# A moved semaphore wait ahead of matmuls and additions with a register-picked operand, in two mixture-of-experts stages

### What is the reference?

```python
# L2_ffn: stage F
topk_probs, topk_idx = jax.lax.top_k(softmax(flat @ router_w.T), 2)
topk_probs = topk_probs / (topk_probs.sum(-1, keepdims=True) + 1e-09)
gates = jnp.einsum('nk,nke->ne', topk_probs, onehot(topk_idx))
h = jax.nn.silu(jnp.einsum('nc,ehc->neh', flat, w1)) * jnp.einsum('nc,ehc->neh', flat, w3)
y = jnp.einsum('neh,ech->nec', h, w2)
out = jnp.einsum('ne,nec->nc', gates, y)
...
# L3_ffn: stage H
top_vals, top_idx = jax.lax.top_k(xn @ Wr + br, 2)
w = jax.nn.softmax(top_vals, axis=-1)
for e in range(8):
    h = jax.nn.gelu(xn @ W1[e] + b1[e], approximate=False)
    y = y + (h @ W2[e] + b2[e]) * w_full[..., e, None]
```

### What was edited?

In four kinds of step the wait for the operand that the step reads (xT, hT, or the finished down matmul) no longer stands as an instruction of its own ahead of the register operations; it is attached to the first matmul or addition. The second wait of these steps (for the output buffer to be free) stays where it was. In stage H the first expert number of the step is read from its word in front of the attached wait, too. No other instruction is changed.

```diff
--- before.py
+++ after.py
@@ -2511,21 +2511,19 @@
 
         def up(t):
             e = experts.of(t, 0)
-            pe.wait_ge(self.xT_ready, t + 1)
             if t >= 1:
                 pe.wait_ge(self.h_ready, t)
             nc.tensor.matmul(self.pUp[:, 0:m.hidden], self.xT[t % 2],
                              self.w_up[:, bass.ds(e, 1), :].rearrange("p o f -> p (o f)"),
-                             start=True, stop=True).then_inc(self.up_done, 1)
+                             start=True, stop=True)._wait_ge(self.xT_ready, t + 1).then_inc(self.up_done, 1)
 
         def gate(t):
             e = experts.of(t, 2)
-            pe.wait_ge(self.xT_ready, t + 1)
             if t >= 1:
                 pe.wait_ge(self.act_ready, t)
             nc.tensor.matmul(self.pGate[:, 0:m.hidden], self.xT[t % 2],
                              self.w_gate[:, bass.ds(e, 1), :].rearrange("p o f -> p (o f)"),
-                             start=True, stop=True).then_inc(self.gate_done, 1)
+                             start=True, stop=True)._wait_ge(self.xT_ready, t + 1).then_inc(self.gate_done, 1)
 
         def turn_h(t):
             pe.wait_ge(self.act_ready, t + 1)
@@ -2540,13 +2538,14 @@
 
         def down(t):
             e = experts.of(t, 1)
-            pe.wait_ge(self.hT_ready, t + 1)
             if t >= 1:
                 pe.wait_ge(self.y_ready, t)
             for c, (f0, nf) in enumerate(m.chunks):
                 last = nc.tensor.matmul(self.pY[:, 0:D], self.hT[t % 2][0:nf, c, :],
                                         self.w_down[0:nf, bass.ds(e, 1), c, :].rearrange("p o d -> p (o d)"),
                                         start=(c == 0), stop=(c == len(m.chunks) - 1))
+                if c == 0:
+                    last._wait_ge(self.hT_ready, t + 1)
             last.then_inc(self.down_done, 1)
 
         return phases(None, turn, None, up, None, gate, None, turn_h, None, down)
@@ -2657,7 +2656,6 @@
             last.then_inc(self.turned, 1)
 
         def up(p):
-            pe.wait_ge(self.xT_ready, p + 1)
             if p >= 2:
                 pe.wait_ge(self.act_ready, p - 1)
             for i in range(2):
@@ -2665,6 +2663,8 @@
                 last = nc.tensor.matmul(self.pUp[p % 2][:, i * m.hidden:(i + 1) * m.hidden], self.xT[p % 2][:, i, :],
                                         self.w_up[:, bass.ds(e, 1), :].rearrange("p o f -> p (o f)"),
                                         start=True, stop=True)
+                if i == 0:
+                    last._wait_ge(self.xT_ready, p + 1)
             last.then_inc(self.up_done, 1)
 
         def turn_h(p):
@@ -2678,7 +2678,6 @@
             last.then_inc(self.h_turned, 1)
 
         def down(p):
-            pe.wait_ge(self.hT_ready, p + 1)
             if p >= 1:
                 pe.wait_ge(self.down_read, p)
             for i in range(2):
@@ -2687,6 +2686,8 @@
                     last = nc.tensor.matmul(self.pY[:, i * D:(i + 1) * D], self.hT[p % 2][:, i, c, :],
                                             self.w_down[:, bass.ds(e, 1), c, :].rearrange("p o d -> p (o d)"),
                                             start=(c == 0), stop=(c == C - 1))
+                    if i == 0 and c == 0:
+                        last._wait_ge(self.hT_ready, p + 1)
             last.then_inc(self.down_done, 1)
 
         return phases(None, turn, None, up, None, turn_h, None, down)
@@ -2729,11 +2730,12 @@
         def finish(p):
             u = p % self.SLOTS
             self.slot_free(dve, p)
-            dve.wait_ge(self.down_done, p + 1)
             for i in range(2):
                 e = experts.of(2 * p + i, 1)
                 last = dve.tensor_tensor(self.yc[p % 2][:, i, :], self.pY[:, i * D:(i + 1) * D],
                                          self.b_down[:, bass.ds(e, 1), :].rearrange("p o f -> p (o f)"), ALU.add)
+                if i == 0:
+                    last._wait_ge(self.down_done, p + 1)
             last.then_inc(self.down_read, 1)
             dve.wait_ge(self.down_read, p + 1)
             for i in range(2):
```

### What does the profiler show before the change?

One profiled execution on the slowest core, in us unless ns is written; L12 is line 12 of the kernel. 1 busy time (PEld: TensorE's weight loads), 2 busy tenths in 40 slices (PEclk: granted clock), 3 DMA queues, 4 the chain that ended last, 5 costly groups with the idle time before them and its releaser, 6 DMA issues. The chain is left out here.

```text
span 2243.9 us, 40650 instructions
## 1 busy us (share of the span) xinstructions
PE 1671.7 (75%) x10498; PEld 1323.0 (59%) x10498; DVE 1272.3 (57%) x3866; ACT 942.6 (42%) x2414; POOL 1062.6 (47%) x1051
## 2 busy tenths in 40 slices
PE   3999955039990799399967666999689877864881
PEld 2777744017770688399954454777567656753761
DVE  5999945129996766455568764323842238621442
ACT  1444422213330454144458453566556446521440
POOL 3999910734441700011100176776437765477664
PEclk9999965559995899699988667999889998875995
DMA  9960030511212510200022012223112232222533
GB/s 206 282 153 2 1 65 5 168 31 45 55 42 75 191 28 22 85 2 2 2 83 69 12 53 73 75 78 110 49 31 82 73 111 58 58 70 63 164 97 124
DMA packets 203404, 168.18 MB, mean 75 GB/s; under 512 B 46306, under 2 KB 177823, under 8 KB 201659
## 3 DMA queue, kind: packets, MB, share of 16 engines
q1 hardware_dynamic: 179803, 115.87, 20.4%
q0 software_dynamic: 23392, 49.71, 6.6%
HBM read 91.83 MB, written 78.59 MB: 76 GB/s over the span
## 5 line engine op out<-in xcount | busy, mean ns | idle before, releaser
L2373 POOL DMA_INDIRECT dram_F_rows<-Z_XM,Z_F_rows x128 | 123.6, 966 | 162.4 <-DVE Z_F_rows L2332 122.4
L2612 POOL DMA_INDIRECT dram_F_result<-Z_y,Z_place x144 | 143.0, 993 | 98.3 <-ACT Z_y L2582 61.8
L2754 POOL DMA_INDIRECT dram_H_result<-Z_y,Z_place x144 | 141.4, 982 | 99.2 <-DVE Z_y L2740 65.8
L2597 DVE TENSOR_TENSOR Z_act_h<-Z_h,psum 128x341 f32<-128x341 f32 x144 | 73.6, 511 | 193.8 <-PE psum L2526 175.9
L786 POOL TENSOR_TENSOR all_X<-all_X,all_L_ffn_bo 128x128 f32<-128x128 f32 x64 | 29.1, 456 | 324.9 <-DVE D_lnb L120 324.9
L2373 POOL DMA_INDIRECT dram_H_rows<-Z_XM,Z_H_rows x128 | 122.9, 960 | 44.0 <-issue 41.6
L1596 POOL DMA_INDIRECT dram_B_result<-B_y,B_place x80 | 78.4, 981 | 131.9 <-DVE B_y L1583 90.4
L116 DVE BATCH_NORM_STATS2 all_STATS<-all_X 128x6 f32<-128x128 f32 x512 | 119.8, 283 | 36.0 <-DVE all_X L409 10.3
L2735 DVE TENSOR_TENSOR Z_h<-psum,Hw_b_down 128x128 f32<-128x128 f32 x144 | 40.6, 291 | 171.4 <-DMA dram_H_result<-Z_y,Z_place 83.6
L2547 PEld LDWEIGHTS psum<-Fw_w_down,Z_hT 128*128 128x128 f32 (+1 forms) x864 | 110.4, 193 | 37.7 <-issue 24.0
L2547 PE MATMUL psum<-Fw_w_down,Z_hT 128*128 (+1 forms) x864 | 125.1, 281 | 8.5 <-ACT Z_hT L2574 3.6
(11 more groups left out here) (428 smaller groups left out, 4945.0 us busy)
## 6 DMA issues: line engine op xcount, KB each, us to landing
dram_F_rows<-all_blank SPq DMA_DIRECT2D x1, 9504.0 KB, 56.7
dram_H_rows<-all_blank SPq DMA_DIRECT2D x1, 9504.0 KB, 79.3
Z_xt<-dram_F_rows SPq DMA_DIRECT2D x72, 132.0 KB, 2.3
Z_xt<-dram_H_rows SPq DMA_DIRECT2D x72, 132.0 KB, 2.2
D_w<-in_L_ffn_Wr POOLq DMA_DIRECT2D x8, 1024.0 KB, 5.3
Z_part<-dram_F_result SPq DMA_DIRECT2D x32, 256.0 KB, 3.3
Z_part<-dram_H_result SPq DMA_DIRECT2D x32, 256.0 KB, 4.0
dram_B_rows<-all_blank SPq DMA_DIRECT2D x1, 5200.0 KB, 31.9
```

Source lines behind the costliest of these rows:

```text
L2373: pool.indirect_dma_start(self.rows.rearrange("n c -> (n c)").unsqueeze(1), bass.IndirectOffsetOnAxis(ap=self.ROWS[:, t, k:k + 1], axis=0) ...
L2597: dve.tensor_tensor(self.act_h[t % 2], self.h[t % 2], self.pGate[:, 0:m.hidden], ALU.mult).then_inc(self.act_ready, 1)
L2612: pool.indirect_dma_start(self.result, bass.IndirectOffsetOnAxis(ap=self.place[v][:, t % 2:t % 2 + 1], axis=0), self.y[u][:, t % 2, :], No ...
L2754: pool.indirect_dma_start(self.result, bass.IndirectOffsetOnAxis(ap=self.place[v][:, i:i + 1], axis=0), self.y[u][:, i, :], None, bounds_c ...
```

### What were the times without the change?

| | before |
|---|---|
| time, median of 3 | 2231.56 us (2230.86 to 2243.73) |
| profiled execution, own time | 2245.65 us |
| its span | 2243.9 us |
| TensorE matmuls busy | 1671.7 us (75%) |
| TensorE weight loads busy | 1323.0 us (59%) |
| VectorE busy | 1272.3 us (57%) |
| ScalarE busy | 942.6 us (42%) |
| GpSimd busy | 1062.6 us (47%) |
| stage F's down matmuls | from 1376.6 to 1823.0 us |
| stage H's down matmuls | from 1832.1 to 2203.9 us |

### What happened to the run time?

Faster: a run takes 1.0% less time than it did.

| | before | after | ratio | 95% interval |
|---|---|---|---|---|
| first comparison, medians | 2232.19 us | 2212.94 us | 0.9897 | 0.9849 to 0.9946 |
| repeated in more rounds, medians | 2243.13 us | 2210.54 us | 0.9857 | 0.9835 to 0.9878 |

The change makes the kernel 1.0 to 1.4% faster, 19 to 33 us. That lies within the forecast range of 2204 to 2237 us, but it is 2.6 to 4.3 times the forecast 7.5 us. Both ratios lie beyond the 1% within which the forecast had put most of its chances, the first one barely and with an interval that reaches back inside.

The account below looks back on a forecast made before the run. TensorE was taken to pace most of the two stages. Up matmuls' 5.4 us plus VectorE additions' 4.2 us made 9.6 us; about 2 us off for GpSimd-paced stretches left 7.5 us less: 2224 us, range 2204 to 2237 us.

Parts of the forecast that it names:

- the gate's: TensorE, gate matmul: its moved wait was already met by the up matmul, so no gain was counted.
- The cost of one step: Register operations turning the expert's number into an address cost about 0.3 us when behind the last wait, on TensorE and VectorE.
- The number of up matmuls: Moved waits for xT that show: 10 in the gated stage, 8 in the Gelu stage; 18 x 0.3 us = 5.4 us.
- the 2 us that were taken off for stretches paced by GpSimd: About 2 us deducted from the 9.6 us for waits in stretches paced by GpSimd's indirect DMAs.
- idle time named "issue": More gain than forecast is possible if some idle time put down to issue also sits behind a moved wait; no size.
- Steady stretches: TensorE paces most of the two stages, and most of its steps were said not to gain.
- The last stage: VectorE: all 72 additions end up to 0.3 us earlier, but only 14 down matmuls wait for them: 4.2 us.
- The way to slower: TensorE's sequencer, held at a matmul, reaches following work later: 0.05 us on 288 steps, 14 us, 2246 us; slower by over 1%: 0.03.

### Why the forecast had the direction but a quarter to two fifths of the size

**The main cause.** The change does two things, and both save time. First, the register operations no longer stand between the release of xT, hT or the down matmul and the instruction that uses it: the weight load follows ScalarE's copy by 0.05 us instead of 0.32 us. With this alone, the instruction count of before being restored by waits already met, the kernel took 0.9934 of the time before (0.9912 to 0.9957), 15 us less. Second, one wait instruction less in most steps of TensorE, 557 in all: the changed kernel, timed in more rounds, took 0.9857 (0.9835 to 0.9878), another 17 us or 0.03 us for each instruction. Its first comparison, 0.9897 (0.9849 to 0.9946), leaves 8 us for them and alone couldn't tell them from nothing. The opposite experiment agrees in direction: 648 wait instructions more in the kernel before cost 1.35%, 30 us, in part because they, too, stand behind the release where a step waits for data.

**The step that failed: the wait instructions had no term.** The forecast priced the moved waits by what they release, and called the gate's worthless, as the up matmul had already met it. For the order that is right: the matmul queue's idle time ahead of the gate stayed (10.1 us before, 10.5 us with the order alone). But a wait instruction that is met still takes its turn in the sequencer, about 0.1 us until the next one starts. With two more waits written in each changed step the idle time ahead of the gate's matmuls rose to 14.4 us. This missing term is the 8 to 17 us above.

**The cost of one step was right.** The forecast took 0.3 us for register operations behind the last wait. The traces show 0.27 us on TensorE (0.32 to 0.05 us, register operations alone) and 0.35 us on VectorE (0.39 to 0.04 us), where in 60 of 72 additions a wait instruction stood behind the release as well and is about 0.1 us of it.

**The number of up matmuls was about right, but the order alone gave twice the forecast.** The forecast counted 18 up matmuls that wait for ScalarE's copy. In the changed kernel the weight loads of 19 up matmuls start within 0.1 us of that copy's end. So do those of 8 down matmuls, behind the copy into hT, and these had no term. With the order alone the matmul queue's idle time fell by 4.4 us ahead of the up matmuls (5.4 us forecast), by 1.2 us ahead of the gated stage's down matmuls (none forecast) and by 3.2 us ahead of the last stage's, which wait for VectorE's addition (4.2 us forecast). That is 8.4 us of the 15 us measured (10 to 20 us); where the rest lies isn't shown. No run shows the 2 us that were taken off for stretches paced by GpSimd. The forecast's remark that idle time named "issue" might sit behind a moved wait was true of the name: ahead of the gated stage's up weight loads there were 15.0 us of "issue" in 33 times, and after the change 0.4 us in 1. But the weight loads' idle time lies largely beside matmuls in flight, and the matmul queue had only 0.5 us of "issue" there, so those 15 us were no missing term.

**Steady stretches didn't gain, as forecast.** From tile to tile stage F takes a median of 2.34 us and a lower quartile of 2.18 us, the same before and after (starts of ScalarE's scaling of the result). In a steady stretch of before, 1500 to 1508 us, the matmul queue shows no idle time over 0.15 us ahead of the changed matmuls to give back. The gain is in the slower steps, where other stages' work stands between: the upper quartile fell from 2.98 to 2.57 us. The slack of the steady step is small, though: with one wait instruction more in each of its three changed steps the lower quartile rose to 2.29 us. Stage F's moved waits alone gave 0.9939, 14 us.

**The last stage.** The forecast gave its additions on VectorE 4.2 us. Their move alone measured 0.9977 (0.9949 to 1.0005), 5 us, in line with that but not clear of zero. Its matmuls' waits alone gave 0.9967 (0.9943 to 0.9990), 7 us, against 8 waits times 0.3 us, 2.4 us, of the forecast. The change also moves something else there that no run separates: in 18 of 72 steps of each kind the wait stood ahead of the read of a new word of expert numbers (0.30 us), and now stands behind it.

**The way to slower cost nothing that shows, but its mechanism is there.** It held that a sequencer stopped at the matmul would reach its next work later. In one up step of the last stage of the changed kernel the last register operation ended at 1923.24 us and the weight load waited for the copy until 1924.59 us. The next register operation, of the pair's second tile and without a wait of its own, started only then, at 1924.59 us:

```profile
1924.16 0.38 ACT L2702 ACTIVATE Z_xT<-psum 128x256 f32<-128x256 f32 x1
...
1924.59 0.30 PEld L2663 LDWEIGHTS psum<-Hw_w_up,Z_xT 128*128 128x128 f32 x2 [0.98 <-ACT Z_xT L2702]
```
```profile
L2663 PEldq ALU_OP  x2: 36/36/36, 1924.6 to 1924.7; - x2
```

So the sequencer did stand still; the gain is that its work for the first tile was already done. The Trainium skill, "Perfetto Trace Analysis", section "Tensor Engine Instruction (MATMUL, LD_WEIGHTS)", says that such an instruction is pushed with its wait into a wait queue and the sequencer goes on to the next one, while by "Sequencer-only Instruction (DRAIN, etc)" an instruction of the sequencer itself holds it up for its wait. The trace agrees that the load leaves at once when its wait sits on it (0.05 us, against 0.32 us when it sat on a register operation), but the step above shows no register operation run past a load that waits.

**What stays open.** The split between place and count rests on two comparisons on different chips, each against the kernel before on the same chip. The granted clock differed a little between the sets: its mean over the span was 0.8507 with the instructions put back against 0.8519 of before, and 0.8520 in the changed kernel against 0.8497 of before. Among executions of one kernel the time falls by about 1.2 us for 0.001 more of clock (an estimate from all timed executions), so at equal clocks the 17 us for the instructions would be about 13 us. How an instruction less shortens the whole kernel by 0.03 us, where most of the steps aren't held up by it, isn't shown step by step.

### What carries over to other kernels?

When an operand is picked by a register, attach the wait for its data to the instruction that uses it, and let the address be worked out ahead of it. Price idle time named "issue" as possibly a wait with sequencer work behind it: look for register operations on that line, but read its size in the matmul queue, as the weight loads are also idle beside matmuls in flight. And count the sequencer's instructions in a stage whose steps last 2 to 3 us; a wait already met is not free.

### What did the runs show of the hardware?

- An EVENT_SEMAPHORE on the path behind the release costs 0.105 us on TensorE (two cost 0.21 us more between a copy and the weight load that waits for it) and about 0.1 us on VectorE (one more, 0.50 us instead of 0.39 us). The Trainium skill, "Advanced Engine Details and Errata", section "Network/Comms", gives 50 to 100 ns for a sequencer's reading of a semaphore; the measured 0.105 us for a whole instruction lies just above that.
- Averaged over all steps of this kernel, one wait instruction cost 0.03 us when taken away (17 us for 555; 8 us by the first comparison) and 0.047 us when added (30 us for 648).
- In the changed kernel TensorE's sequencer ran no register operation while a weight load waited for its semaphore, from 1923.24 to 1924.59 us in one step of the last stage; the next one, without a wait of its own, started with the load.
- Waits written one after another are not one instruction each: up to two go into one EVENT_SEMAPHORE, and the last one goes onto the next instruction, be it a register operation. Three repeated waits made one instruction more, not two.
